# Second norm: 1/std of the second to fourth pair on GpSimd, the last two units normalised by VectorE

### What is the reference?

```python
x = L0_attn_x                                # 16 x 512 x 128, f32
xn = layernorm(x)                            # (x - mean) / sqrt(var + 1e-5), over the last axis
s = L0_attention(xn)                         # softmax attention
g = silu(L0_ffn(xn, ...))                    # 8 experts, one for each token
x = x + s * g
xn = layernorm(x)                            # the second norm: the change is here
s = L1_attention(xn, W_qkv)                  # 16 heads, softplus features, linear attention
g = silu(L1_ffn(xn, router_W, router_b, ...))  # top-1 of 8 experts
x = x + s * g
```

### Which lines change?

For the pairs 1 to 3 (of 0 to 3) the variance, 1/std and the shift of the second norm are computed by GpSimd, with a power of -1/2 as the first value and one Newton step, in operations of its own; pair 0 stays with VectorE as it was. VectorE's statistics wait until GpSimd has read those of the pair before. The units 6 and 7 are both normalised and rounded by VectorE, where before it was unit 7 alone. In GpSimd's order the three pairs stand after the first layer's experts and before the loads of the second layer's weights.

```diff
--- before.py
+++ after.py
@@ -116,6 +116,7 @@
         nw_y = sb("nw_y", [P, 2, 2 * KU], F32)
         nw_a = sb("nw_a", [P, 2 * KU], F32)
         nw_w = sb("nw_w", [P, 2 * KU], F32)
+        neg_half = sb("neg_half", [P, 2 * KU], F32)
         shift = sb("shift", [P, 2, 2 * KU], F32)
         lg = sb("lg", [P, NT, E], F32)
         best = sb("best", [P, NT], F32)
@@ -197,7 +198,7 @@
 
         ONLY = [["r0", "t_mm", "t_hi", "t_lo", "v_mm", "v_hi", "v_lo", "score", "rmax", "expd", "rcp", "pt", "pt_hi",
                  "pt_lo", "pv", "att"],
-                ["silu", "times_att", "added", "under_top", "gate_e"]]
+                ["silu", "times_att", "added", "sums", "power", "under_top", "gate_e"]]
         L = [{n: sem(f"{n}_{l}") for n in NAMES + ONLY[l]} for l in range(2)]
         LIN = {n: sem(f"lin_{n}") for n in ["qk", "v", "sq", "v_one", "norm2", "r0", "newton", "qn", "exp", "sp", "kv", "qt",
                                             "kvs", "qts", "out", "rdn", "att"]}
@@ -363,6 +364,7 @@
             g.memset(pad_rows, 0).then_inc(s_const, 1)
             pool.wait_ge(s_const, 1)
             g.memset(pad_rows[:, :, D:D + 1], NT * P).then_inc(s_const, 1)
+            g.memset(neg_half[:], -0.5)
             g.memset(ones16[:], 1.0).then_inc(s_const, 1)
             g.memset(below16[:], -1.0).then_inc(s_const, 1)
             g.memset(ident32[:], 0.0).then_inc(s_const, 1)
@@ -450,12 +452,49 @@
                                              y_sb[:, s % 4, t, :], None, bounds_check=NT * P - 1,
                                              oob_is_err=False).then_inc(S[f"st{r}"], 16)
 
+            def inv_std_of_second_norm(j):
+
+                S = L[1]
+                step = S["power"]
+                done = 9 * (j - 1)
+                of = stats[:, :, :, :].rearrange("p a k t -> p (a k) t")
+                between, within_halves = (mv[:, :, :, i].rearrange("p a k -> p (a k)") for i in range(2))
+                y, w = nw_y[:, j % 2, :], nw_w[:]
+                pool.wait_ge(S["stats"], 2 * KU * (j + 1))
+                pool.wait_ge(S["rstd"], j)
+                g.tensor_tensor(between, of[:, :, 1], of[:, :, 4], ALU.subtract).then_inc(step, 1)
+                g.tensor_tensor(nw_a[:], of[:, :, 1], of[:, :, 4], ALU.add).then_inc(S["sums"], 1)
+                g.tensor_tensor(within_halves, of[:, :, 2], of[:, :, 5], ALU.add).then_inc(S["sums"], 1)
+                pool.wait_ge(step, done + 1)
+                g.tensor_tensor(between, between, between, ALU.mult).then_inc(step, 1)
+                pool.wait_ge(S["sums"], 2 * j)
+
+                g.tensor_scalar(within_halves, within_halves, 4.0 / D, 4.0 * LN_EPS, ALU.mult, ALU.add).then_inc(step, 1)
+                g.tensor_scalar(nw_a[:], nw_a[:], -0.5, None, ALU.mult).then_inc(step, 1)
+                pool.wait_ge(step, done + 3)
+                g.tensor_tensor(nw_v[:], between, within_halves, ALU.add).then_inc(step, 1)
+                past(pool, S["xn"], 2 * KU * (j - 1))
+                pool.wait_ge(step, done + 5)
+                g.tensor_tensor(y, nw_v[:], neg_half[:], ALU.pow).then_inc(step, 1)
+                pool.wait_ge(step, done + 6)
+                g.tensor_tensor(w, y, y, ALU.mult).then_inc(step, 1)
+                pool.wait_ge(step, done + 7)
+                g.tensor_tensor(w, w, nw_v[:], ALU.mult).then_inc(step, 1)
+                pool.wait_ge(step, done + 8)
+                g.tensor_scalar(w, w, -1.0, 3.0, ALU.mult, ALU.add).then_inc(step, 1)
+                pool.wait_ge(step, done + 9)
+                g.tensor_tensor(y, y, w, ALU.mult).then_inc(S["newton"], 1)
+                pool.wait_ge(S["newton"], 1 + 3 * NEWTON + j)
+                g.tensor_tensor(shift[:, j % 2, :], nw_a[:], y, ALU.mult).then_inc(S["rstd"], 1)
+
             for u in range(NU):
                 pool.wait_ge(s_x[u], 16)
             weights_high(0, ew1, ew2)
             token_slots(0)
             scatter(0)
             experts(0)
+            for j in range(1, NJ):
+                inv_std_of_second_norm(j)
             pool.wait_ge(L[1]["added"], NU)
             weights_high(1, fw1, fw2)
             token_slots(1)
@@ -526,7 +565,7 @@
                 def body(j):
                     for p in range(2):
 
-                        if 2 * j + p < NU - 1:
+                        if l == 0 or 2 * j + p < NU - 2:
                             normalised(2 * j + p, j, p)
                     if l == 0 and within(j + 1, NJ):
                         inv_std(j + 1)
@@ -779,6 +818,8 @@
                     else:
                         finished_x(u)
                     x = unit(x_sb, u)
+                    if l == 1:
+                        past(dve, S["sums"], 2 * (u // 2) - 2)
                     for k in range(KU):
                         v.bn_stats(stats[:, u % 2, k, :], x[:, k, :]).then_inc(S["stats"], 1)
 
@@ -811,12 +852,11 @@
                     v.scalar_tensor_tensor(out=shift[:, j % 2, :], in0=nw_a[:], scalar=-0.5, in1=y,
                                            op0=ALU.mult, op1=ALU.mult).then_inc(S["rstd"], 1)
 
-                def rstd_from_bits(j):
-
-                    y, w = nw_y[:, j % 2, :], nw_w[:]
-                    first = (1 + 3 * NEWTON) * j
-                    past(dve, S["xn"], 2 * KU * (j - 1))
-                    dve.wait_ge(S["norm_step"], NORM_STEPS * (j + 1))
+                def rstd_from_bits():
+
+                    y, w = nw_y[:, 0, :], nw_w[:]
+                    first = 0
+                    dve.wait_ge(S["norm_step"], NORM_STEPS)
 
                     v.tensor_scalar(y.bitcast(I32), nw_v[:].bitcast(I32), -0.5, float(RSQRT_SEED + 7 * 2 ** 22),
                                     ALU.mult, ALU.add).then_inc(S["newton"], 1)
@@ -830,24 +870,25 @@
                         v.scalar_tensor_tensor(out=y, in0=w, scalar=1.5, in1=y, op0=ALU.add, op1=ALU.mult
                                                ).then_inc(S["newton"], 1)
                     dve.wait_ge(S["newton"], first + 3 * NEWTON + 1)
-                    v.scalar_tensor_tensor(out=shift[:, j % 2, :], in0=nw_a[:], scalar=-0.5, in1=y,
+                    v.scalar_tensor_tensor(out=shift[:, 0, :], in0=nw_a[:], scalar=-0.5, in1=y,
                                            op0=ALU.mult, op1=ALU.mult).then_inc(S["rstd"], 1)
 
-                def normalised(u):
+                def normalised(u, p):
 
                     dve.wait_ge(S["rstd"], NJ)
                     dve.wait_ge(S["lo"], u - 1)
                     j = u // 2
                     for k in range(KU):
-                        n = KU + k
-                        ins = v.tensor_scalar(xnf[:, 1, k, :], unit(x_sb, u)[:, k, :], nw_y[:, j % 2, n:n + 1],
+                        n = p * KU + k
+                        ins = v.tensor_scalar(xnf[:, p, k, :], unit(x_sb, u)[:, k, :], nw_y[:, j % 2, n:n + 1],
                                               shift[:, j % 2, n:n + 1], ALU.mult, ALU.add)
                     link(ins)
 
                 def halves(u, p):
                     hl = unit_hl(u)
-                    if l == 0 or u == NU - 1:
-                        if u < NU - 1:
+                    on_act = NU if l == 0 else NU - 2
+                    if l == 0 or u >= on_act:
+                        if u < on_act:
                             dve.wait_ge(S["xn"], KU * (u + 1))
                         v.tensor_copy(hl[:, :, 0, :], xnf[:, p, :, :]).then_inc(S["hi"], 1)
                     dve.wait_ge(S["hi"], u + 1)
@@ -862,12 +903,13 @@
                     if within(j + 1, NJ):
                         for p in range(2):
                             statistics(2 * j + 2 + p)
-                        variance(j + 1)
-                        if l == 1:
-                            rstd_from_bits(j + 1)
-                    if j == NJ - 1:
-                        normalised(NU - 1)
+                        if l == 0:
+                            variance(j + 1)
+                    if l == 1 and j == NJ - 1:
+                        normalised(2 * j, 0)
                     halves(2 * j, 0)
+                    if l == 1 and j == NJ - 1:
+                        normalised(2 * j + 1, 1)
                     if l == 0 and within(j + 1, NJ):
                         rstd(j + 1)
                     halves(2 * j + 1, 1)
@@ -882,7 +924,10 @@
                 for u in range(2):
                     statistics(u)
                 variance(0)
-                (rstd, rstd_from_bits)[l](0)
+                if l == 0:
+                    rstd(0)
+                else:
+                    rstd_from_bits()
                 for j in range(NJ):
                     body(j)
                 if l == 1:
```

### What did one profiled run look like?

One profiled execution on the slowest core, in us unless ns is written; L12 is line 12 of the kernel. 1 busy time (PEld: TensorE's weight loads), 2 busy tenths in 40 slices (PEclk: granted clock), 3 DMA queues, 4 the chain that ended last, 5 costly groups with the idle time before them and its releaser, 6 DMA issues.

```text
span 669.1 us, 18726 instructions
## 1 busy us (share of the span) xinstructions
PE 504.4 (75%) x5747; PEld 430.7 (64%) x5748; DVE 514.8 (77%) x1134; ACT 481.5 (72%) x1020; POOL 335.9 (50%) x353
## 2 busy tenths in 40 slices
PE   1267999999998999999202474898977999999900
PEld 0255777777777888888101463788876888889800
DVE  4988879899975767677299969889883776767738
ACT  2886888888887767677358875777773776767647
POOL 3600007777733767677400323777770476767720
PEclk9977999999999999999655567999999999999955
DMA  7999000343322434333350370333222244434257
GB/s 258 328 250 242 8 2 25 99 113 111 103 57 46 94 81 91 73 81 74 115 199 1 41 87 18 98 100 94 83 84 47 49 85 82 88 77 88 54 208 296
DMA packets 109950, 69.14 MB, mean 103 GB/s; under 512 B 79194, under 2 KB 93600, under 8 KB 109888
## 3 DMA queue, kind: packets, MB, share of 16 engines
q1 hardware_dynamic: 90048, 47.28, 27.5%
q0 software_dynamic: 19840, 21.07, 13.5%
HBM read 30.93 MB, written 33.18 MB: 96 GB/s over the span
## 4 chain that ended last, share of the span: by engine, by line
PE 49%; DVE 19%; ACT 14%; issue 9%; POOL 4%; DMA 2%; SPq 1%; ACTq 1%; POOLq 0%; DVEq 0%
PE bank L1193 13%; PE bank L1194 13%; PE bank L1195 12%; POOL experts_y L449 4%; PE bank L1310 3%; ACT tv L514 3%; ACT slots L523 3%; PE bank L1375 3%; ACT pt L671 2%; DVE stats L783 2%; PE bank L1361 2%; DVE h L1130 1%; DVE w L1166 1%; DVE x_sb L1173 1%; ACT h L679 1%
## 5 line engine op out<-in xcount | busy, mean ns | idle before, releaser
L449 POOL DMA_INDIRECT experts_y<-prob,ids x156 | 170.8, 1095 | 104.7 <-DVE prob L1136 57.9
L671 ACT ACTIVATE pt<-bank,b 128x256 f32<-128x256 f32 x312 | 122.6, 474 | 61.6 <-PE bank L1195 40.0
L438 POOL DMA_INDIRECT sorted_rows<-xn,pos x128 | 127.3, 995 | 39.4 <-issue 38.4
L1193 PE MATMUL bank<-w,h 128*128 x624 | 121.2, 218 | 6.3 <-DVE h L1130 4.6
L1194 PE MATMUL bank<-w,h 128*128 x624 | 118.6, 218 | 0.1
L1195 PE MATMUL bank<-w,h 128*128 x624 | 118.6, 218 | 0.0
L1193 PE MATMUL bank<-xgt,w 128*128 128x256 f16 x312 | 86.0, 276 | 5.4 <-DVE h L1128 2.9
L1194 PE MATMUL bank<-xgt,w 128*128 128x256 f16 x312 | 85.8, 275 | 0.0
L1195 PE MATMUL bank<-xgt,w 128*128 128x256 f16 x312 | 85.8, 275 | 0.0
L1126 DVE CAST h<-pt 128x512 f16<-128x512 f32 x78 | 35.4, 454 | 50.4 <-ACT pt L671 50.3
L1193 PEld LDWEIGHTS bank<-w,h 128*128 128x128 f16 x624 | 60.3, 97 | 16.5 <-issue 13.3
(11 more groups left out here) (200 smaller groups left out, 1492.1 us busy)
## 6 DMA issues: line engine op xcount, KB each, us to landing
sorted_rows<-slots SPq DMA_DIRECT2D x2, 5031.0 KB, 36.6
w<-experts_y SPq DMA_DIRECT2D x16, 512.0 KB, 7.6
x_sb<-in_L_attn_x SPq DMA_DIRECT2D x8, 512.0 KB, 6.0
h<-in_L_ffn_w SPq DMA_DIRECT2D x16, 256.0 KB
h<-in_L_ffn_W SPq DMA_DIRECT2D x16, 256.0 KB, 3.0
out<-x_sb SPq DMA_DIRECT2D x16, 256.0 KB, 2.9
experts_y<-prob,ids POOLq DMA_INDIRECT x156
w<-in_L_ffn_w POOLq DMA_DIRECT2D x16, 128.0 KB, 27.3
```

The source lines that it names most:

```text
L438: g.indirect_dma_start(rows_d[l][:, :], bass.IndirectOffsetOnAxis(pos[:, t:t + 1], 0), xn16[:, t, :], None).then_inc(L[l][f"scat{t % 4}"], 16)
L449: g.indirect_dma_start(y_d[l][:, :], bass.IndirectOffsetOnAxis(ids[:, r, t:t + 1], 0), y_sb[:, s % 4, t, :], None, bounds_check=NT * P - 1 ...
L671: a.activation(h32[:, g, c * TS:c * TS + TS], bank[:, 2 + 2 * (r % 2) + g, c * TS:c * TS + TS], ACT.Gelu if l == 0 else ACT.Relu, bias=b1[ ...
L1193: pe.matmul(out, left(0), right(0), start=start, stop=False)
```

### What were the times without the change?

| what | value |
|---|---|
| median of 3 runs | 671.11 us (670.56 to 673.94) |
| the profiled execution, its own time / span of its trace | 670.88 us / 669.1 us |
| busy: TensorE, VectorE, ScalarE, GpSimd | 75%, 77%, 72%, 50% |
| first silu of the second norm starts | 331.60 us |
| VectorE's variance and 1/std of the second pair | 352.13 to 355.05 us |
| the same of the last pair | 379.51 to 382.76 us |
| ScalarE normalises units 2 to 6, first start of each pair | 356.37, 370.12, 384.07 us |
| VectorE keeps the last logits | 399.14 us |
| VectorE, times attention / add to `x` / low half, each | 1.22 / 1.23 / 1.23 us |
| VectorE, statistics of one unit (8 instructions) | 1.65 us |

### Did it help?

The kernel now needs 1.4% more time.

The changed kernel takes 681.12 us (median of 4 runs), the kernel before 672.35 us in the runs beside it: a ratio of 1.0142, 95% interval 1.0092 to 1.0191, that is about 9.5 us slower (the two medians alone are 8.8 us apart). The span of the trace is 678.4 us against 669.1. VectorE's busy time fell from 514.8 to 507.3 us, GpSimd's rose from 335.9 to 363.9 us. Up to VectorE's addition to `x` of unit 3 both traces run alike (it starts at 349.19 us before and at 349.04 us after); what follows in this norm is where they part.

What follows compares the result with a forecast made beforehand. The prediction took layer 1's weights, issued 13.2 us later behind GpSimd's last chain, to bound VectorE's routing; less 6.7 us of slack, routing starts 6.5 us later, 6 us reaching the end: 677 us, range 671.5 to 682.

Steps and rivals of the forecast that it cites:

- the stage is a relay: Second norm: VectorE and ScalarE wait for each other in a chain, so the work VectorE saves becomes idle time.
- one turn between each two VectorE operations with two SBUF inputs: Second pair's chain: GpSimd gets about one turn between VectorE's operations, four of 1.2 us at once, then two more.
- up to 1 us for the power: GpSimd's chain in the second norm: the power was estimated at up to 1 us, each other small operation at 0.3.
- 4.5 us for a chain with nothing in its way: GpSimd's thirteen small operations a pair in the second norm, most waiting for the one before: 4.5 us undisturbed.
- 9.5 us for the second pair's: Second pair's GpSimd chain, held up by VectorE: 9.5 us, so ScalarE begins that pair 5 us later than before.
- 6.5 for the last one: Last pair's GpSimd chain beside two VectorE operations: 6.5 us, starting near 384.8 instead of 379.5 and ending near 391.3.
- The way to the other side: GpSimd hardly held up, power costing a multiply: chains some 4.3 us, weights in time, about 670 us; no separate chance given.
- The weights as what binds: After the last chain: GpSimd issues layer 1's weights 13.2 us later, and VectorE's routing waits for them.
- the sum, 6.5 us later: Start of VectorE's routing: weights 13.2 us later minus 6.7 us of slack gives 6.5 us, of which 6 reach the end.
- the 5.2 counted for its landing: Layer 1's weight loads: 5.2 us from the last issue to landing, which left 6.7 us before VectorE's routing.

### Why was the prediction right in direction and low in size?

**The main cause, outright.** The change made the kernel 1.42% slower (0.92 to 1.91%, some 9.5 us) because the variance and 1/std of the second and of the last pair of units take GpSimd 10.4 and 8.2 us, where VectorE took 3.0 and 3.3, and both stand in the way of the stage. With the GpSimd part alone undone, the last two units still on VectorE, the kernel took 1.0013 times the time before (0.9993 to 1.0034).

The routing, which the linear attention waits for, started 10.6 us later. The terms by the traces:

- ScalarE began to normalise the second pair 10.4 us after its statistics instead of 4.2. This delays its copies, the logits, and with them VectorE's last statistics by 6.1 us (the last pair's chain began at 385.61 instead of 379.51). From ScalarE's start on the second pair to the start of the last chain it was 23.1 to 23.2 us in every kernel measured.
- The last chain took 4.9 us more. The third pair's chain (6.5 us) costs nothing: it ended at 369.22, and ScalarE came to that pair at 376.17 without a wait.
- From the end of the last chain to the routing it was 16.2 us instead of 16.6. In this 0.4 us three things meet: the second unit on VectorE adds 1.3 us (17.9 us with GpSimd's part undone), VectorE makes two low halves beside GpSimd's chain instead of behind its own, which takes off some 2 us (15.7 to 15.9 us in the three kernels with GpSimd's chains where the routing didn't wait for the weights), and the wait for the weights adds some 0.5 us.

About 1 us of it came back later in the kernel (9.3 us in the span). The last issue of layer 1's scatter was still 10.3 us late (509.38 instead of 499.11), so this happened behind the scatter; by what, the rows don't say.

**That the stage is a relay was right.** It was predicted that taking work off VectorE would give idle time, because ScalarE waits for 1/std and VectorE's last statistics wait behind ScalarE's copies. VectorE waited some 17 us more in the stage. The two chains took 18.6 us in sum in the changed kernel, 15.1 with a multiplication in the power's place, 14.8 with VectorE held until GpSimd had the variance, and 12.4 with both. The routing followed nearly one to one: it came 61.0, 57.2, 57.1 and 54.4 us after a common point. That doesn't go on down to VectorE's own chains. With these (6.3 us in sum, the units as changed) the routing came at 51.5, only 2.9 us earlier for 6.1 us of chain. VectorE's own chains keep its low halves back: ScalarE waited 1.2 us beyond the second pair's chain for one, and two stood behind the last chain.

**That the two engines hold each other up was right, its form was not.** The prediction gave GpSimd one turn between each two VectorE operations with two SBUF inputs. In the changed kernel the first GpSimd operation waited for three of them back to back (3.40 us instead of 0.23), the second for one more (1.30), and then it ran free beside the statistics. Holding VectorE until the variance was ready took the first to 0.23 us, and the routing came 3.9 us earlier. The Trainium skill, "SBUF — State Buffer", section "SBUF: two separate sides", states that the port pair shared by VectorE and GpSimd is an exclusive lock for the whole instruction, which also a VectorE operation with two SBUF inputs takes against a GpSimd one that reads SBUF. The waits in this trace agree, with one exception: the power ran for 2.94 us while VectorE's operations beside it kept their 1.21 and 1.22 us, so it didn't hold the pair for its whole length.

**The terms were mis-sized: the step that failed.** Predicted were up to 1 us for the power, 4.5 us for a chain with nothing in its way, 9.5 us for the second pair's and 6.5 for the last one. The power took 2.93 to 2.94 us, thirteen times its neighbours' 0.22 us, and the chains 10.4 and 8.2 us. Of these VectorE held up 4.2 and 2.0 us, where 5 and 2 were predicted; what is left is some 6.2 us in each, 1.7 more than the 4.5, and the power alone took 1.9 more than its 1 us. So the hold-up was priced about right, though for the second pair by another form than the one that came, and the power was not. With a multiplication in its place the last chain fell to 5.5 us. The second pair's fell by only 0.7 us: without the power, the operations behind it ran into VectorE's next ones. Power and hold-up don't add up; they overlap. The way to the other side that the prediction gave, a GpSimd hardly held up and a power at a multiplication's price, about 670 us, didn't come even with VectorE held and a multiplication in the power's place: the chains took 7.1 and 5.3 us, and the kernel 1.0036 times the time before (1.0009 to 1.0063).

**The weights as what binds: a second path was left out.** It was predicted that VectorE's routing would wait for the second layer's weights, which GpSimd loads only behind its last chain, and the sum, 6.5 us later, was counted along that path. They did come last, but by 1.05 us: the norm's own path, never summed in the prediction, was late by nearly as much. After GpSimd's shift VectorE needs 8.1 us to normalise and round two units (393.84 to 401.94), then 6.8 us for half the routing and the logits that stand behind it (to 408.76). With half the loads issued ahead of the last chain that wait was gone, the routing started 0.5 us earlier, and the kernel took 1.0147 times the time before, no less than with the change. With the prediction's own numbers the other path comes out later than the counted one: its last chain ended 8.5 us later than before (391.3 against 382.8). So by the norm alone the routing would start 8.5 us later, or some 7.5 with the shorter way from there to the routing that was measured here (15.7 us instead of 16.6), against the 6.5 counted. Along the weights, true chains give 9.0 of the 10.6 us (the first load began 15.7 us later and not 13.2); the 16 issues took 0.9 us longer, and the routing began 5.9 us behind the last one instead of the 5.2 counted for its landing. So 677 us, 6 more than before, fell 4 us short of 681.1: 1.2 us because the kernel before ran at 672.35 us beside it and not at 671.11, the rest for the most part by the chains. The measured time lies near the upper end of the stated range of 671.5 to 682.

**Two units on VectorE.** The prediction gave them no term. Alone they put the routing 1.3 us later, inside the interval of the comparison. The same edit moved the first norm's last unit from VectorE to ScalarE, which the prediction passed over: the second norm's first silu starts at 331.45 us instead of 331.60.

### What carries over to other kernels?

Before moving small steps to an idle engine, ask who waits for their last one: here 3 us on the busy engine became 8 to 10 us on the idle one, twice on the same relay, and the busy engine only waited. As an upper bound, put on each such operation the longest run of VectorE operations with two SBUF inputs that may stand before it, and look for a real duration of every operation new to the kernel; a power is not priced by an addition. Where two paths meet at a wait, sum both: the one that ends last may beat the other by 1 us only, and mending it alone gives next to nothing.

### What did the runs show of the hardware?

- A power on GpSimd over 128x16 f32 took 2.93 to 2.94 us in the changed kernel, a multiplication of the same tiles 0.22 us.
- VectorE operations with two SBUF inputs, issued back to back, let a waiting GpSimd operation in only after the third (3.40 us) or the second (2.27 us) where it was the first of its chain, behind 16 to 26 us of idle time on GpSimd; in other stretches it got in after each (1.05 to 1.30 us). What decides between the two wasn't tried.
- The power took 3.98 us when it was issued 0.05 us behind the start of a VectorE low half, 1.04 us more than beside the statistics. VectorE's operations with two SBUF inputs that started while it ran kept their 1.21 and 1.22 us.
